# Eight cores, five layers of cross attention: narrow stages and normalisations in another order, an opening with one queue

## The chip, the cores and the metric

The kernel runs on all 8 cores of one Trainium2 chip (two dies of four cores). Each core works on 4 of the 32 sequences and nothing is exchanged. The metric is the device time in microseconds of the slowest core. Engines are named as in the profile: PE multiplies matrices, DVE, ACT and POOL work element by element, SP only issues transfers.

## The reference, cut to what matters

Tokens `x` are (32, 64, 256), a context `ctx` has the same shape. Four layers follow each other, each adding to `x`:

```python
# layer 0: two cross attentions with 16 heads of 128, then an MLP (exact gelu)
h = layer_norm(x); q, k, v = h @ wq + bq, ctx @ wk + bk, ctx @ wv + bv
k, v = concat(k, bias_k), concat(v, bias_v)          # one more key and value
x = x + softmax(q k^T / sqrt(128)) v @ wo + bo       # twice, with own weights
x = x + gelu(layer_norm(x) @ w_fc1 + b_fc1) @ w_fc2 + b_fc2
# layer 1: 32 query heads on 8 key heads of 8, added mask, residual, layer norm
# layer 2: channel attention; per sequence 64x64 maps over normed x and ctx,
#          a softmax over 256 channels, output map and residual
# layer 3: self attention and cross attention with 16 heads of 16 (multiplied
#          masks), an MLP (tanh gelu) with 1024 hidden units
```

## The kernel before

Each core holds its 256 tokens as two tiles (t = 0, 1) of 128 rows. Everything is float32. Where precision is wanted, each operand is the sum of a high and a low part (`split_high` on ACT writes `w_hi`, `split_low_part` on POOL or DVE writes `w_lo`), and `product` makes three matmuls out of one (L96 to L98).

The weights come as 23 blocks of 1 MB, each of four parts of 128x512. `fetch_block` lets SP issue block w as soon as the third block before it is used up. Blocks 0 and 1 are fetched part by part, in the order written in `start_up`; `HIGH_FIRST` and `LOW_FIRST` are the orders in which their parts are split. Blocks 0 to 15 each serve a pair of heads of the two wide attentions: `keys`, `queries`, `values`, `scores`, a softmax on DVE and ACT, `turn_weights`, `attend` and `output`, with the pair s overlapped with s - 1 and s - 2. `shift_values` on POOL subtracts the two rows of value biases that `fetch_values` has fetched, broadcast over 128 partitions (256 KB a pair).

Every engine has one program, in `build`, and works it off strictly in order; engines meet only at semaphores. The order in which calls stand there is therefore the schedule. After the wide attentions come the MLP (`mlp`), `grouped_attention` (stage two, 8 units), `channel_attention` (stage three, 4 units, two for each tile), `masked_attention` twice (n = 0: self attention, n = 1: cross attention; 4 units each), and the MLP again. The three of them are called the narrow stages: each unit is one tile of 128x512 scores that is masked (DVE), has its maximum taken (DVE) and subtracted (POOL), goes through `exponents` (ACT), is turned (PE), copied (`take_weights`, ACT) and multiplied by the values (PE).

A layer norm of a tile before: DVE adds the output to `x`, measures it (`bn_stats`, `bn_aggr`, variance + eps), POOL takes the power -0.5 (`invert_tile`, L278), DVE writes the normed rows (`normalise_tile`, L289), PE transposes them (`turn_tile`, L302) into one bank, ACT copies both halves of the columns with gain and shift (`take_tile_columns`, L356), and where the next matmuls use split operands DVE splits them (`split_tile_columns`).

`stay_warm` (L326) gives PE matmuls of the identity whose result nobody reads; they fill its waits. The order of PE after stage two, in words: `turn_rows(1)`, `query_bias`, `output(1)`, three warm matmuls, `scores_tensor(0)`; then in `channel_attention`:

```python
        for t in range(NT):
            turn_weights(t * HB)
            turn_weights(t * HB + 1)
            if t == 0:
                scores_tensor(pe, 1)
            attend(t * HB)
            attend(t * HB + 1)
            if t == 0:
                last_layer["keys_tensor"](pe)
                stay_warm(core, pe, 4, 8)
            else:
                last_layer["turn_first"](pe)
                stay_warm(core, pe, 4, 6)
```

## Time and profile before

| | us |
|---|---|
| median of 3 runs (lowest, highest) | 282.35 (282.14, 282.96) |
| the profiled execution, device time | 282.39 |
| its span on the slowest core (core 2) | 280.6 |
| spans of all cores | 277.0 to 280.6 |
| PE busy on core 2 | 257.2 (92% of the span) |
| DVE, ACT, POOL busy on core 2 | 163.9, 148.2, 149.5 |

The device time of the profiled execution is 1.8 us above its span, for what lies before the first and after the last instruction. PE is busy nearly all the time, but part of its work is warm matmuls, so its share says little in the narrow stages. On core 2 the wide attentions last until about 152 us, the first MLP until 171, stage two until 200, stage three until 214, self attention until 238, cross attention until 262, and the second MLP until the end.

### The profile page before, as it was taken

The page shows a single profiled execution, that of the slowest core. Times are in us where ns is not written, and L with a number is a line of the kernel's source. Part 1 is how long each engine was busy: PE and PEld are TensorE (multiplying, and loading weights), DVE is VectorE, ACT ScalarE, POOL GpSimd, SP SyncE. Part 2 cuts the span into 40 slices and gives each one's busy share as a digit, 9 for nine tenths or more (in the row PEclk, how much of TensorE's full clock was granted, in tenths as well). Part 3 has the DMA queues.
Part 4 walks back from the last instruction along what each step waited for, and adds up shares of the span by engine and source line. Part 5 has one row for each costly group of instructions (what it writes and reads, how often), then busy time and mean ns, then how long its engine had stood idle before and what let it go on. Part 6 is the DMA issues. An engine that isn't in the chain of part 4 may idle for free.

```text
span 280.6 us, 5945 instructions; the slowest of 8 cores (277.0 to 280.6 us)
## 1 busy us (share of the span) xinstructions
PE 257.2 (92%) x2316; PEld 234.0 (83%) x2316; DVE 163.9 (58%) x370; ACT 148.2 (53%) x329; POOL 149.5 (53%) x145
## 2 busy tenths in 40 slices
PE   7497999999997999999997999899989799889996
PEld 7486999999997889999987988699768678777895
DVE  2755555455456456455464794784674783594542
ACT  1355856656772477656645534473253682474431
POOL 0129987997774767787751692471110353648300
PEclk9779999999999999999999999999999999999999
DMA  6883995965775225543233030000300000400001
GB/s 101 251 302 97 311 301 179 216 224 207 228 230 190 86 103 192 184 155 111 99 114 128 2 149 0 2 1 4 133 16 2 0 2 2 149 2 0 4 0 37
DMA packets 8378, 31.69 MB, mean 113 GB/s; under 512 B 928, under 2 KB 1568, under 8 KB 5664
## 3 DMA queue, kind: packets, MB, share of 16 engines
q1 hardware_dynamic: 8064, 30.97, 33.8%
q10 hardware_dynamic: 288, 0.36, 1.1%
q8 instruction: 18, 0.29, 0.4%
q14 instruction: 8, 0.07, 0.1%
HBM read 31.07 MB, written 0.26 MB: 112 GB/s over the span
## 4 chain that ended last, share of the span: by engine, by line
PE 70%; DVE 13%; POOL 6%; ACT 4%; issue 3%; DMA 3%; SPq 0%; DVEq 0%; POOLq 0%; ACTq 0%
PE ps L96 14%; PE ps L97 12%; PE ps L98 12%; PE ps L595 6%; POOL w_lo L219 4%; PE ps L326 3%; DMA raw<-in_weights 3%; PE ps L575 3%; DVE score L1742 3%; PE ps L1088 2%; DVE narrow_top L1744 2%; DVE score L1734 2%; PE ps L1079 2%; PE ps L1629 1%; PE ps L1635 1%
## 5 line engine op out<-in xcount | busy, mean ns | idle before, releaser
L219 POOL TENSOR_TENSOR w_lo<-raw,w_hi 128x512 fp32r<-128x512 f32 x76 | 97.4, 1299 | 31.3 <-ACT w_hi L213 27.6
L213 ACT ACTIVATE w_hi<-raw 128x512 fp32r<-128x512 f32 x80 | 47.2, 627 | 2.4 <-DMA raw<-in_weights 2.0
L326 PE MATMUL ps<-ident 128*128 128x128 f32 x252 | 33.2, 278 | 0.0
L326 PEld LDWEIGHTS ps<-ident 128*128 128x128 f32 x252 | 30.4, 192 | 1.0 <-issue 0.7
L96 PE MATMUL ps<-h_hi,w_hi 128*128 128x256 f32 x96 | 28.0, 291 | 1.5 <-POOL w_lo L219 0.9
L278 POOL TENSOR_TENSOR rstd<-spread,minus_half 128x1 f32<-128x1 f32 x14 | 8.3, 592 | 39.3 <-DVE spread L258 39.3
L98 PE MATMUL ps<-h_hi,w_lo 128*128 128x256 f32 x96 | 27.3, 284 | 0.0
L97 PE MATMUL ps<-h_lo,w_hi 128*128 128x256 f32 x96 | 27.2, 283 | 0.0
L686 ACT ACTIVATE q<-ps,cols 128x256 f32<-128x256 f32 x32 | 13.4, 470 | 22.3 <-PE ps L98 22.3
L819 DVE SCALAR_TENSOR_TENSOR c_lo<-ps,cols,c_hi 128x256 fp32r<-128x256 f32 x32 | 14.0, 478 | 18.3 <-ACT c_hi L710 18.3
L814 DVE TENSOR_TENSOR v<-ps,value_shift 128x512 f32<-128x512 f32 x16 | 11.1, 691 | 22.8 <-PE ps L98 20.9
L96 PE MATMUL ps<-ctx_hi,w_hi 128*128 128x256 f32 x64 | 18.6, 290 | 4.2 <-DVE w_lo L219 3.0
L96 PE MATMUL ps<-w_hi,c_hi 128*128 128x256 f32 x64 | 19.3, 302 | 1.2 <-DVE c_lo L819 0.9
L96 PEld LDWEIGHTS ps<-h_hi,w_hi 128*128 128x128 f32 x96 | 18.4, 192 | 2.5 <-issue 1.4
L595 PE MATMUL ps<-weight_t,v 128*128 128x128 f32 x128 | 18.4, 287 | 1.3 <-ACT weight_t L701 1.3
L96 PE MATMUL ps<-w_hi,ctx_hi 128*128 128x256 f32 x64 | 19.6, 307 | 0.0
L595 PEld LDWEIGHTS ps<-weight_t,v 128*128 128x128 f32 x128 | 15.5, 191 | 3.6 <-ACT weight_t L701 3.1
L97 PE MATMUL ps<-w_lo,ctx_hi 128*128 128x256 f32 x64 | 18.4, 288 | 0.0
L97 PEld LDWEIGHTS ps<-h_lo,w_hi 128*128 128x128 f32 x96 | 18.4, 192 | 0.0
L98 PE MATMUL ps<-w_hi,ctx_lo 128*128 128x256 f32 x64 | 18.4, 287 | 0.0
L98 PEld LDWEIGHTS ps<-h_hi,w_lo 128*128 128x128 f32 x96 | 18.4, 191 | 0.0
L97 PE MATMUL ps<-ctx_lo,w_hi 128*128 128x256 f32 x64 | 18.2, 285 | 0.0
(174 smaller groups left out, 672.8 us busy)
## 6 DMA issues: line engine op xcount, KB each, us to landing
raw<-in_weights SPq DMA_DIRECT2D x21, 1024.0 KB, 5.3
values_raw<-in_value_rows SPq DMA_DIRECT2D x16, 256.0 KB, 6.5
raw<-in_weights SPq DMA_DIRECT2D x7, 256.0 KB, 8.6
row<-in_row SPq DMA_DIRECT2D x1, 512.0 KB, 8.9
row<-in_row SPq DMA_DIRECT2D x1, 384.0 KB, 7.8
row<-in_row SPq DMA_DIRECT2D x1, 288.0 KB, 6.2
raw<-in_weights ACTq DMA_DIRECT2D x1, 256.0 KB, 7.8
ctx_cols<-in_ctx_cols SPq DMA_DIRECT2D x1, 256.0 KB, 6.8
```

What stands on the lines that cost most here:

```text
L96: pe.matmul(out, sh, mh, start=start, stop=False)
L97: pe.matmul(out, sh, ml, start=False, stop=False)
L98: return pe.matmul(out, sl, mh, start=False, stop=stop)
L213: act.activation(core.w[w % RING][0][:, i, :], core.raw[w % RAW][:, i, :], ACT.Copy).then_inc(core.w_hi_done, 1)
L219: engine.tensor_tensor(lo[:, i, :], core.raw[w % RAW][:, i, :], hi[:, i, :].bitcast(F32), ALU.subtract).then_inc(core.apart_done.get((w, i ...
L326: pe.matmul(bank(core, at)[:, 0:P], core.ident[:], core.ident[:], start=True, stop=True)
L575: last = pe.matmul(bank(core, BANK_S)[b * SEQ:(b + 1) * SEQ, at:at + SEQ], q[s % 2][:, h, own], k[s % 2][:, h, keys_at], start=True, stop= ...
L595: last = pe.matmul(by_sequence[:, b], v[s % 2][:, b, h * HD:(h + 1) * HD], weight_t[s % 2][:, h, b].rearrange("p a q -> p (a q)"), start=T ...
L686: last = act.activation(q[s % 2][:, h, :], bank(core, BANK_Q)[:, h * TOK:(h + 1) * TOK], ACT.Identity, bias=col(core, "bq", s * HP + h))
L814: dve.tensor_tensor(v[s % 2][:], bank(core, BANK_V).rearrange("p (b n) -> p b n", b=HB), shift, ALU.add).then_inc(v_done, 1)
L819: last = dve.scalar_tensor_tensor(c[s % 2][1][:, h, :], bank(core, BANK_C)[:, h * TOK:(h + 1) * TOK], col(core, "bias_v", s * HP + h), c[s ...
L1742: dve.tensor_tensor(sc, sc, bias, ALU.add).then_inc(biased, 1)
```

## The change

**Opening.** SP issues all first transfers, in the order context columns, part (0,0), x, column vectors, identity, then (0,2), (0,1), (1,0), (1,1), (1,2), (0,3), (1,3). ACT issues one small transfer of the bias rows of pairs 0 and 1 on one partition; PE spreads them over the partitions with two matmuls against rows of +1 and -1, and ACT copies the result. The broadcast transfers of these two pairs and their work on POOL go. POOL now makes six of the eight low parts, DVE two. PE gets further matmuls of zeros.

**Normalisation.** The rows are only centred (`center_tile`, which waits for the mean), and the reciprocal deviation is put into a diagonal matrix (`scale_tile`); `turn_scaled_tile` is a plain matmul of the centred rows with it, so that turning and scaling are one step. The second half of the columns goes into another bank and is taken by DVE (`share_tile_columns`) beside ACT.

**Narrow stages.** In stage three, keys of the cross attention come ahead of the first turned weights, and the turn of LN3's first tile and the first keys and queries of the self attention come ahead of the last two units' products. In self attention the first tile's LN4, its queries for the cross attention (`take_queries(1, ...)`) and the turn of its rows come ahead of the second output; the rest of the second tile's normalisation (`second_add`) stands in the cross attention behind the first mask. Many warm matmuls go. The high and low splits of the second block of the first MLP come ahead of its normalisation.

```diff
-HIGH_FIRST = (0, 0), (0, 1), (0, 2), (1, 0), (0, 3), (1, 1), (1, 2), (1, 3)
-LOW_FIRST = (0, 0), (0, 1), (0, 2), (1, 1), (1, 2), (1, 3)
+HIGH_FIRST = (0, 0), (0, 2), (0, 1), (1, 0), (1, 1), (1, 2), (0, 3), (1, 3)
+LOW_FIRST = (0, 1), (1, 0), (1, 1), (1, 2), (0, 3), (1, 3)
...
+def center_tile(core, dve, n, t):
+
+    dve.wait_ge(core.gathered, step(n, t) + 1)
+    dve.tensor_scalar(core.rows[:, t, :], core.x[:, t, :], core.moments[:, n, t, 0:1], None, ALU.subtract).then_inc(core.centered, 1)
+
+
+def scale_tile(core, dve, n, t):
+
+    dve.wait_ge(core.rstd_done, step(n, t) + 1)
+    dve.tensor_scalar(core.diagonal[t][:], core.ident[:], core.rstd[:, n, t:t + 1], None, ALU.mult).then_inc(core.rows_done, 1)
...
+def turn_scaled_tile(core, pe, m, t):
+
+    pe.wait_ge(core.centered, NT * GAIN_OF[m] + t + 1)
+    pe.wait_ge(core.rows_done, NT * GAIN_OF[m] + t + 1)
+    own = slice(t * P, (t + 1) * P)
+    for c, target in enumerate((turned_bank(core)[:, 0, own], second_turned(core, m, t))):
+        last = pe.matmul(target, core.rows[:, t, c * P:(c + 1) * P], core.diagonal[t][:], start=True, stop=True)
+    last.then_inc(core.turned, 1)
...
+def share_tile_columns(core, dve, m, t):
+
+    dve.wait_ge(core.turned, NT * m + t + 1)
+    own, at = slice(t * P, (t + 1) * P), GAIN_OF[m] * CH + 1
+    dve.tensor_scalar(core.whole[:, 1, own], second_turned(core, m, t), col(core, "gain", at), col(core, "shift", at),
...
+    def first_shifts(pe):
+
+        pe.wait_ge(first_rows_in, 16)
+        pe.wait_ge(signs_done, 2)
+        for i in range(2):
+            last = pe.matmul(bank(core, BANK_C), signs[:, i, :], first_rows[:, i].rearrange("p s n -> p (s n)"), start=i == 0, stop=i == 1)
+        last.then_inc(shifts_made, 1)
+
+    def take_first_shifts(act):
+        act.wait_ge(shifts_made, 1)
+        for s in range(FIRST):
+            act.activation(value_shift[s][:], bank(core, BANK_C)[:, s * HP * HD:(s + 1) * HP * HD], ACT.Copy).then_inc(value_shift_done, 1)
+
     def gpsimd(pool):
+        for i in range(2):
+            pool.memset(signs[:, i, :], 1.0 - 2.0 * i).then_inc(signs_done, 1)
         invert(core, pool, LN1)
-        shift_values(pool, 0)
-        pool.wait_ge(core.h_lo_done, CH * (SPLIT_OF[TURN_LN1] + 1))
-        pool.wait_ge(core.w_lo_done, PARTS - 1)
-        for w, i in ((1, 1), (1, 2), (0, 3), (1, 3)):
+        for w, i in LOW_FIRST:
             split_low_part(core, pool, w, i)
...
             if boundary(s) and s > 0:
+                invert_tile(core, pool, LN2, 0)
                 split_low_part(core, pool, s + 2, 0)
-                for t in range(NT):
-                    invert_tile(core, pool, LN2, t)
+                invert_tile(core, pool, LN2, 1)
...
             if s == 1:
                 exponents(act, s - 1)
-                split_high(core, act, s + 1, 0)
                 take_queries(act, s)
                 take_weights(act, s - 1)
-                split_high(core, act, s + 1, 1)
+                split_high(core, act, s + 1, 0)
                 exponents(act, s)
                 take_attended(act, s - 1)
+                split_high(core, act, s + 1, 1)
...
-        stay_warm(core, pe, 5, 4)
+        third["query_bias"](pe, 0)
         turn_rows(1)
-        third["query_bias"](pe, 0)
         third["query_bias"](pe, 1)
         output(1)
-        stay_warm(core, pe, 5, 3)
         third["scores_tensor"](pe, 0)
-        stay_warm(core, pe, 5, 10)
+        pe.wait_ge(core.x_done, X_MLP0 + 3)
+        last_keys_tensor(pe)
+        stay_warm(core, pe, 5, 2)
...
+        turn_weights(0)
+        stay_warm(core, pe, 5, 3)
+        turn_weights(1)
+        attend(0)
+        attend(1)
+        scores_tensor(pe, 1)
+        stay_warm(core, pe, 4, 6)
+        last_layer["turn_first"](pe)
+        turn_weights(2)
+        await_first_tile(core, pe, TURN_LN3)
+        last_layer["keys_queries_tensor"](pe, 0, 0)
+        turn_weights(3)
+        last_layer["keys_queries_tensor"](pe, 1, 0)
+        attend(2)
+        attend(3)
...
-    WARM = (2, 2, 4, 2), (6, 4, 4, 2)
+    WARM = (0, 0, 4), (4, 4, 4)
...
         if n == 0:
-            await_first_tile(core, pe, TURN_LN3)
-            keys_queries_tensor(pe, 0, 0)
-            keys_queries_tensor(pe, 1, 0)
             values_tensor(pe, 0, 0)
-            turn_norm_tile(core, pe, TURN_LN3, 1)
+            pe.wait_ge(core.x_done, X_L2)
             scores(0)
+            turn_scaled_tile(core, pe, TURN_LN3, 1)
...
         else:
+            scores(0)
             values_tensor(pe, 1, 0)
-            turn_norm_tile(core, pe, TURN_LN4, 0)
+            turn_scaled_tile(core, pe, TURN_LN4, 1)
+            pe.wait_ge(v_done[1], 1)
             values_tensor(pe, 1, 1)
...
+        if n == 0:
+            output(0)
+            attend(2)
+            attend(3)
+            value_bias(1)
+            turn_scaled_tile(core, pe, TURN_LN4, 0)
+            turn_rows(1)
             await_first_tile(core, pe, TURN_LN4)
             queries_tensor(pe, 0)
...
+            output(1)
...
+        else:
+            take_queries(1, 0)
+            values_scalar(act, 1, 0)
+            take_tile_columns(core, act, TURN_LN4, 1)
+            take_queries(0, 1)
+            take_queries(1, 1)
+            exponents(0)
+            values_scalar(act, 1, 1)
...
+    def second_add(dve):
+
+        dve.wait_ge(o_made, NT)
+        add_tile_to_x(core, dve, 4, 1, BANKS_O[0][1])
+        dve.wait_ge(core.x_done, X_L2 + NT)
+        measure_tile(core, dve, LN4, core.x, 1)
+        gather_tile(core, dve, LN4, 1, 1e-5)
+        center_tile(core, dve, LN4, 1)
...
+    def lower_last(dve):
+
+        dve.wait_ge(shifted, 2 * UNITS - 1)
+        lower(dve, 1, UNITS - 1)
...
+        mask_scores(0)
         if n == 0:
...
+            scale_tile(core, dve, LN3, 1)
             dve.wait_ge(biases_done, 1)
...
+        else:
+            second_add(dve)
+        find_top(0)
+        if n == 1:
+            scale_tile(core, dve, LN4, 1)
+        mask_scores(1)
+        find_top(1)
...
                 invert(core, pool, CONTEXT)
+                for i in range(PARTS - 1):
+                    split_low_part(core, pool, MLP0_BLOCK + 1, i)
...
-                split_low(core, pool, MLP0_BLOCK + 1)
+                split_low_part(core, pool, MLP0_BLOCK + 1, PARTS - 1)
```

## Rows read from the trace of the kernel before

**Rows 1.** The page's first line.
```profile
span 280.6 us, 5945 instructions; the slowest of 8 cores (277.0 to 280.6 us)
```
**Rows 2.** Span and mean granted TensorE clock of a late and an early core.
```profile
core 2: 280.6 us, clock 0.988
core 3: 277.0 us, clock 0.999
```
**Rows 3.** Busy time of the engines by stretch, core 2, with granted clock (PEclk).
```profile
11.00:17.60 6.60, 5.93 (x27) 5.25 (x26) 5.74 (x13) 3.07 (x6) 1.58 (x2) 0.50 0.89 258
200.20:219.40 19.20, 17.64 (x129) 14.23 (x128) 12.75 (x40) 9.32 (x29) 3.50 (x5) 1.00 0.15 55
219.40:242.50 23.10, 20.34 (x234) 16.83 (x235) 14.60 (x33) 12.67 (x32) 9.72 (x11) 1.00 0.14 46
242.50:266.20 23.70, 21.86 (x260) 19.34 (x260) 16.03 (x34) 13.04 (x31) 13.56 (x13) 1.00 0.01 2
```
**Rows 4.** Timeline of the opening, core 2: start, us, engine, line, [idle before].
```profile
7.53 0.63 ACT L429 ACTIVATE ctx_hi<-ctx_cols 128x512 fp32r<-128x512 f32 x1 [4.61 <-DMA ctx_cols<-in_ctx_cols]
...
9.94 0.39 PE L96 MATMUL ps<-ctx_hi,w_hi 128*128 128x256 f32 x1 [2.98 <-DVE w_lo L219]
...
18.77 0.84 ACT L686 ACTIVATE q<-ps,cols 128x256 f32<-128x256 f32 x2 [2.85 <-PE ps L98]
...
20.30 5.19 POOL L219 TENSOR_TENSOR w_lo<-raw,w_hi 128x512 fp32r<-128x512 f32 x4 [4.95 <-ACT w_hi L213]
...
28.14 0.39 PE L96 MATMUL ps<-ctx_hi,w_hi 128*128 128x256 f32 x1 [1.19 <-POOL w_lo L219]
...
32.82 1.16 PE L595 MATMUL ps<-weight_t,v 128*128 128x128 f32 x8
```
**Rows 5.** Timeline between the two wide attentions, POOL and PE.
```profile
81.99 3.78 POOL L219 TENSOR_TENSOR w_lo<-raw,w_hi 128x512 fp32r<-128x512 f32 x3 [0.96 <-ACT w_hi L213]
...
90.71 0.36 PE L96 MATMUL ps<-h_hi,w_hi 128*128 128x256 f32 x1 [0.66 <-DVE h_lo L378]
```
**Rows 6.** Timeline of PE at the joints of the later stages.
```profile
163.02 0.36 PE L96 MATMUL ps<-w_hi,hidden_hi 128*128 128x256 f32 x1 [0.35 <-DVE hidden_lo L957]
...
200.15 1.13 PE L1330 MATMUL ps<-channel,rows 64*128 64x256 f32 x8
...
219.44 0.73 PE L1588 MATMUL ps<-apart,q 32*64 32x128 f32 x32 [0.36 <-ACT q L1688]
...
242.47 0.73 PE L1588 MATMUL ps<-apart,q 32*64 32x128 f32 x32 [0.70 <-ACT q L1688]
...
266.24 0.36 PE L96 MATMUL ps<-h_hi,w_hi 128*128 128x256 f32 x1
```
**Rows 7.** Timeline of ACT: the last exponents of self and of cross attention.
```profile
231.12 0.63 ACT L1692 ACTIVATE score<-score 128x512 f32<-128x512 f32 x1 [0.24 <-POOL score L1725]
...
254.21 0.63 ACT L1692 ACTIVATE score<-score 128x512 f32<-128x512 f32 x1 [0.24 <-POOL score L1725]
```
**Rows 8.** Timeline of DVE and POOL in self and cross attention.
```profile
220.24 0.69 DVE L1734 TENSOR_TENSOR score<-ps,masks 128x512 f32<-128x512 f32 x1 [1.79 <-PE ps L1588]
...
229.28 0.69 DVE L1744 TENSOR_REDUCE narrow_top<-score 128x8 f32<-128x512 f32 x1
...
243.20 0.69 DVE L1734 TENSOR_TENSOR score<-ps,masks 128x512 f32<-128x512 f32 x1 [2.38 <-PE ps L1588]
...
242.12 2.49 POOL L219 TENSOR_TENSOR w_lo<-raw,w_hi 128x512 fp32r<-128x512 f32 x2
```
**Rows 9.** Groups by line and shape, 171 to 266 us: busy us, mean ns of one.
```profile
L326 PE MATMUL ps<-ident 128*128 128x128 f32 x186 | 24.7, 280 | 0.0
...
L1742 DVE TENSOR_TENSOR score<-score,mask_bias 128x512 f32<-128x512 f32 x8 | 7.8, 975 | 0.2
...
L250 DVE BATCH_NORM_STATS2 stats<-x 128x6 f32<-128x256 f32 x10 | 4.3, 428 | 0.3
...
L289 DVE TENSOR_SCALAR rows<-x,moments,rstd 128x256 f32<-128x256 f32 x8 | 3.3, 412 | 2.7 <-POOL rstd L278 2.6
```

More of the change, by code:

```diff
@@ L116, in __init__ @@
         self.ident = sb("ident", [P, P])
+        self.diagonal = [sb(f"diagonal{t}", [P, P]) for t in range(NT)]
         self.raw = [sb(f"raw{i}", [P, PARTS, PART]) for i in range(RAW)]
@@ L612, in output, with zeros @@
         last.then_inc(o_made, 1)
+    def zeros(pe, times):
+        for _ in range(times):
+            pe.matmul(bank(core, BANK_T)[:, 0:P], weight_t[0][:, 0, 0], weight_t[0][:, 0, 0], start=True, stop=True)
     def tensor(pe):
@@ L769, in scalar @@
         take_weights(act, ALL_PAIRS - 1)
+        for i in range(2):
+            split_high(core, act, MLP0_BLOCK + 1, i)
         take_attended(act, ALL_PAIRS - 1)
@@ L1887, in _ @@
                 third["keys_tensor"](pe)
-                second["tensor"](pe, third)
+                second["tensor"](pe, third, last["keys_tensor"])
                 third["tensor"](pe, last)
@@ L1916, in _ @@
                 third["scalar"](act, 0)
-                third["scalar"](act, 1, lambda act: last["stand_apart_scalar"](act, 1, 1))
+                for x in range(2):
+                    last["stand_apart_scalar"](act, 1, x)
+                third["scalar"](act, 1, lambda act: take_tile_columns(core, act, TURN_LN3, 0))
                 last["scalar"](act, 0)
```

427 lines of the change are left out of this document (241 added, 186 removed).

## The prediction

> **What bounds the kernel now.** I read the spans of the cores first. The slowest core's span is 280.6 us [rows 1], but core 3 needs only 277.0 [rows 2]. Both do the same work, so the 3.6 us are lost somewhere on one of them. Then the stretches with the granted clock: on core 2 PE ran at 0.50 of full speed, its 1.2 GHz level, from 11.0 to 17.6 us, after an idle time of 2.98 us ahead of the first keys at 9.94, and at full speed in every other stretch shown [rows 3, 4]. Core 3's mean is 0.999, so the reader sees both where the cores part (the opening) and one cause. In the middle, pairs of heads follow each other with PE never idle; the change leaves them alone, so nothing is to be had there.
>
> Then the timelines. In the opening the last waits of PE are for POOL: its low splits start only at 20.30, and the third pair's keys wait for one until 28.14 [rows 4]. In the narrow stages PE looks busy (17.64 of 19.20 us, 20.34 of 23.10, 21.86 of 23.70 [rows 3]), but 186 of its instructions are warm matmuls [rows 9]; from their busy time of 24.7 us, of which successive ones overlap, I estimate that they fill some 20 us. The bound there is the order: the row of self attention's first scores at 219.44 waits for a chain through ACT, the one of cross attention at 242.47 too [rows 6]. Between them DVE works through four units, from 220.24 to 229.97, or 2.4 us each [rows 8].
>
> **The change part by part.** All places are on core 2's clock, so the sum is made against 280.6.
>
> *Opening.* Ahead of the first keys stand the landing of the context columns at 7.53, two ACT instructions of 0.63, one of DVE [rows 4]. The change puts two copies of 128x256 between ACT's two: 0.42 each, as the two for q, which take 0.84 [rows 4], so 0.9 later. One queue in order of use may bring the first two transfers sooner; the trace does not show by how much: nothing at the low end, 2.0 us if core 2 became like an early core at the high end. I take 0.9, so the first keys stay at 9.9. The two spreading matmuls and the zeros fill PE up to there, so I take it that the clock stays up. Then first scores come at 18.4 and not 20.1, because keys, values and queries of the first pair no longer run at half speed (5.93 us busy in that stretch [rows 3]; half of it, 3.0, is the most that can be won), less some 1.3 for eight groups of zeros and four plain matmuls where transposes were. POOL starts at about 12, with six splits of 1.3 (5.19 for four [rows 4]): 7.8 us, but each waits for its high part, the last ends near 22.3. It had ended at 25.5 and still had value biases ahead. Now ACT is late: the high part of block 2 stands behind q and the first turned weights, so its low part ends at 25.7, keys start there instead of 28.14, and the next high part stands behind the first attended values: the attend at 32.82 [rows 4] comes at 31.0. **Gain 1.8**; bounds 0 (ACT's order eats it) and 3.6 (the whole difference of the cores [rows 2]).
>
> *Second normalisation.* Three splits of POOL, 81.99 to 85.77 [rows 5], stand ahead of the first power; one of 1.26 now goes behind it. Centring (0.41 as the bound, L289 [rows 9]) hides behind POOL, the diagonal is half as wide. The turn comes 0.9 sooner, then keys wait for the split put back; the queries at 90.71 [rows 5] come at 90.05. **Gain 0.65** (0 to 1.0).
>
> *First MLP.* Ahead of it nothing: its norm ends in eight warm matmuls that stay, and they, not DVE, set its start. Inside, the wait of 0.35 at 163.02 [rows 6] goes with three of POOL's four splits. **Gain 0.4** (0 to 0.5).
>
> *Stage three.* Bias and output no longer stand with warm matmuls ahead of the first scores: they come when the normed rows are there, 198.1 against 200.15 [rows 6], 2.05 sooner. DVE gives part of it back: the second tile's normed rows stand behind more work, so the second tile's scores start 0.75 later than they could, and its tops stand behind `add_vector`, stats and centring. But the turn of LN3's first tile no longer waits for the last products: keys and queries are made between the turned weights. Self attention's first scores: products of the last units end at 212.9, values 0.9, so **213.8 against 219.44** [rows 6], 5.6 sooner.
>
> *Self attention.* DVE begins at 214.7 instead of 220.24 [rows 8], having the second tile's stats (0.43 [rows 9]) and centring ahead. Its four units are broken once: the second scores need the second tile's turn, copy, keys and queries, and DVE's own `stand_apart`; that costs about 1.3. A bias add beside POOL takes 0.975 in the mean [rows 9]. The last top ends at 225.7 instead of 229.97: 4.2 sooner. The last exponent, 231.12 before [rows 7], starts at 226.9. From it to cross attention's first scores were 10.7 us; now the second output, its sum, the turn of LN4 and the context's values are off that path, and I count 7.0 (product 0.6, row turns, output 0.9, sum and stats 1.3, power 0.7, diagonal, turn 0.45, column copy 0.45, queries 1.0, q 0.35, the rest waits between engines). **234.5 against 242.47** [rows 6], 8.0 sooner.
>
> *Cross attention.* Here the debt is paid. DVE has `second_add` between the first mask and the first top: sum, stats 0.43, two small ones, centring 0.41 [rows 9], 1.7 in all, and the diagonal behind the top; queued behind it are PE's turn, the second queries and scores. Queued behind that diagonal too is POOL: the bias of the output waits for it, then stand two splits of 2.49 together [rows 8], and only then the first subtraction. It comes at 243.7, five us behind its top. ACT then has the exponents, four copies of values, and four high splits in a row: its last exponent starts at 250.2 against 254.21 [rows 7]: 4.0 sooner. The tail is 10.1 us instead of 11.4 (the first output's sum and the second tile overlap better), and ends in the same warm matmuls. **The second MLP starts at 260.9 against 266.24** [rows 6], 5.3 sooner; all of stages three and four gain this much, bounds 3.0 and 8.5.
>
> Sum: 1.8 + 0.65 + 0.4 + 5.3 = 8.2. The profiled execution took 282.39 with a span of 280.6, which leaves 1.8 around it; 282.4 - 8.2 = **274.2**. The median of the runs, 282.35, is the same number.
>
> **Rules weighed.** On the opening: on core 2 the context columns landed at 7.53 with two queues busy [rows 4], and no row shows one queue. The Trainium skill, DMA: Bandwidth & Descriptors, section "Issuing engines are not separate DMA queues", says that transfers issued by different engines run on the same 16 DMA engines and interleave, and that several issuers save issue time only. By that rule merging them wins no bandwidth, only order; no run here shows it yet.
> On the clock: the row of 11.00 to 17.60 shows 0.50 after an idle PE [rows 3, 4]. The Trainium skill, TensorE: Matmul & The Clock Gate, Part 1, says that the clock falls to 1.2 GHz when PE has been idle and returns after sustained work; the trace agrees, and the rule speaks against a change that drops warm matmuls.
>
> **The rivals.**
> *Opening gives nothing.* The insertion on ACT, and block 2's late high part, cost what the clock gives; for it speaks that ACT waits for PE, which waits for a new transfer. 274.2 + 1.8 = 276.0. By the rule on queues above this is the likelier end of the opening.
> *Cross attention is not held by POOL and ACT.* If the two splits and the copies hide, the end is set by DVE's last subtraction, near 248.0, and the second MLP starts 2 us sooner: 272.2. Against it: the bias add cannot start before 239.
> *The clock falls in cross attention.* PE has nothing from 235.6 to 238.6, 3.0 us, as long as the gap ahead of 11.0 us. Values, queries and scores behind it, 2.4 us of work, double; POOL and ACT being late anyway hide most of it: 0.5 to 2.5 more, 274.7 to 276.7.
> *Slower than before: the clock falls early in stage three and stays.* Warm matmuls are fewer there from 200 to 242. PE was busy 17.64 + 20.34 = 38 us in these stretches [rows 3], about 10 of it warm; 28 us at half speed cost 28 more, of which I estimate that 6 fall into waits: 22, so 296. It decides from 14 us of work at half speed on. Against it: no wait in the new order there is longer than 1.3 us.
> *The change moves nothing.* The joints may be bound by something that a new order does not touch, the sum of DVE's work; DVE is busy 14.60 of 23.10 us in self attention [rows 3], so this is poor: 282.
>
> **How the numbers follow.** Forecast 0.54 (its own range 272.5 to 276), opening nothing 0.14, not held 0.13, clock in cross attention 0.10, clock early 0.05, nothing moved 0.04. The range leaves out the last two and the far ends of the bounds: low 270.5 (opening 3.6 and two more in cross attention), high 278.5 (opening 0 and narrow stages 3.0). Below and above 0.3%, about what a measurement of this kernel can tell from no change: faster 0.92, same 0.02, slower 0.06.
>
> **What would show it.** Full clock on core 2 from 11 to 17.6 us and an attend near 31; cores closer than 3.6 us; first scores (each less 2.9 for what came before) of stage three near 195.3, of self attention near 211, of cross attention near 231.6; POOL's first subtraction there late, behind two splits; the second MLP's first matmul near 258. Wrong would make it: the first keys later than 11, a granted clock of 0.50 anywhere behind 200, or the last exponent of cross attention bound by another engine than ACT.

## The result: 1.0% slower, and the profile after

The changed kernel takes 285.43 us (median; 284.67 to 285.65) beside 282.25 for the kernel before in the same comparison: a ratio of 1.0099, interval [1.0079, 1.0119]. In a second comparison (after_again below) it is 1.0082, [1.0057, 1.0107]. The prediction, 274.2 with a range from 270.5 to 278.5, was wrong, in its sign too.

The page's first line, and span and mean granted clock of two cores; they answer to [rows 1, 2].

```profile
span 283.7 us, 5876 instructions; the slowest of 8 cores (280.7 to 283.7 us)
```
```profile
core 0: 280.7 us, clock 0.987
core 3: 283.7 us, clock 0.982
```

The busy time by stretch on core 3 with the granted clock, between the joints that answer to those of [rows 3]: the columns are those of [rows 3].

```profile
11.00:17.60 6.60, 6.60 (x47) 6.60 (x47) 3.16 (x12) 1.67 (x4) 2.23 (x2) 1.00 0.93 334
201.30:217.80 16.50, 15.38 (x107) 11.77 (x106) 12.40 (x38) 9.54 (x28) 1.65 (x3) 1.00 0.19 65
217.80:239.10 21.30, 17.06 (x209) 13.29 (x209) 15.32 (x37) 11.70 (x28) 9.48 (x9) 1.00 0.00 1
239.10:269.30 30.20, 25.19 (x249) 21.83 (x249) 20.32 (x46) 12.27 (x28) 15.62 (x14) 0.83 0.12 36
```

Stage three is 16.5 us long (19.2 before), self attention 21.3 (23.1), and cross attention 30.2 (23.7), with the granted clock at 0.83 in the mean. The joints of PE by its timeline, for [rows 6]:

```profile
166.31 0.36 PE L98 MATMUL ps<-w_hi,hidden_hi 128*128 128x256 f32 x1 [1.05 <-DVE hidden_lo L1045]
...
201.34 1.14 PE L1424 MATMUL ps<-channel,rows 64*128 64x256 f32 x8
...
217.77 0.72 PE L1687 MATMUL ps<-apart,q 32*64 32x128 f32 x32
...
239.10 0.72 PE L1687 MATMUL ps<-apart,q 32*64 32x128 f32 x32
...
269.33 0.36 PE L98 MATMUL ps<-h_hi,w_hi 128*128 128x256 f32 x1
```

From joint to joint this makes, against core 2 before, two wins of 2.9 and 1.7 us and a loss of 6.5. The other cores lose some 3 us too, but partly in other places, so one core isn't enough. From the timelines of PE I took, on each of the 8 cores, the distances between fixed events, and their means over the cores: A, start to the first keys; B, from there to the attend of pair 1; C, from the attend of pair 7 to that of pair 8, across the second normalisation; D, from the attend of pair 15 to the MLP's second layer (its norm and its start); E, that second layer; F, to stage three's first scores; G, to those of self attention; H, to those of cross attention; I, to the second MLP's first output. The rest is the same in all kernels within 0.1 us in the mean. Numbers parted by a slash are the means of different sorts of cores: in H of those where the clock stayed up and those where it fell, in I of those where it fell briefly or not at all and those where it fell for longer (in the changed kernel core 6 with 29.0 and cores 3 and 4 with 30.2). The last column is the ratio to the time of the kernel before.

| kernel | A | B | C | D | E | F | G | H | I | of before |
|---|---|---|---|---|---|---|---|---|---|---|
| before | 8.6 | 22.3 | 18.6 | 15.2 | 8.1 | 29.1 | 19.2 | 23.0 | 23.8 | 1 |
| changed | 10.8 | 22.3 | 19.5 | 16.4 | 7.7 | 27.3 | 16.4 | 21.3/22.7 | 27.8/29.0/30.2 | 1.0099 |
| changed, again | 10.7 | 22.0 | 19.5 | 16.4 | 7.7 | 27.3 | 16.4 | 22.7 | 27.8/29.0 | 1.0082 |
| warm_cross | 10.4 | 22.3 | 19.5 | 16.4 | 7.7 | 27.3 | 16.4 | 21.3/22.7 | 27.8 | 1.0021 |
| warm_both | 10.3 | 22.0 | 19.5 | 16.4 | 7.7 | 27.3 | 16.4 | 21.3 | 27.8 | 0.9994 |
| first_high | 8.1 | 24.0 | 19.5 | 16.4 | 7.7 | 27.3 | 16.4 | 21.3 | 27.8 | 0.9996 |
| ports | 10.3 | 21.9 | 19.4 | 15.1 | 7.6 | 27.3 | 16.4 | 21.3/22.4 | 27.8/29.1/30.2 | 0.9974 |
| pool_order | 10.8 | 22.3 | 19.5 | 16.4 | 7.7 | 27.3 | 16.4 | 21.3 | 26.6 | 0.9976 |
| both_orders | 10.9 | 22.1 | 19.5 | 16.4 | 7.7 | 27.3 | 16.4 | 21.3 | 25.3 | 0.9923 |
| open_plain | 8.2 | 22.2 | 19.5 | 16.4 | 7.7 | 27.3 | 16.4 | 21.3 | 27.8 | 0.9964 |
| act_order | 8.2 | 20.7 | 19.5 | 16.4 | 7.7 | 27.3 | 16.4 | 21.3 | 27.8 | 0.9903 |
| norm_order | 10.4 | 22.3 | 18.8 | 15.0 | 7.6 | 27.3 | 16.4 | 21.3 | 27.8 | 0.9905 |
| all_parts | 8.1 | 21.9 | 18.8 | 15.0 | 7.6 | 27.3 | 16.4 | 21.3 | 25.3 | 0.9756 |
| all_act | 8.0 | 20.6 | 18.8 | 15.0 | 7.6 | 27.3 | 16.4 | 21.3 | 25.3 | 0.9722 |

The changed kernel loses in A (2.2), C (0.9), D (1.2), and I (4.0 to 6.4); it wins in E (0.4), F (1.8), G (2.8) and H (0.1 to 1.7).

**Opening.** The timeline of core 3 for [rows 4]:

```profile
4.47 3.78 PE L550 MATMUL ps<-first_rows,signs 1*128 1x512 f32 x4 [0.91 <-DMA first_rows<-in_value_rows]
...
8.17 3.36 PE L680 MATMUL ps<-weight_t 128*128 128x128 f32 x14
...
8.28 0.66 ACT L556 ACTIVATE value_shift<-ps 128x256 f32<-128x256 f32 x2 [3.76 <-PE ps L550]
8.82 1.32 ACT L217 ACTIVATE w_hi<-raw 128x512 fp32r<-128x512 f32 x2
...
11.18 0.56 PE L98 MATMUL ps<-ctx_hi,w_hi 128*128 128x256 f32 x1
11.54 0.41 PE L99 MATMUL ps<-ctx_lo,w_hi 128*128 128x256 f32 x1
11.75 0.42 PE L100 MATMUL ps<-ctx_hi,w_lo 128*128 128x256 f32 x1
11.97 0.41 PE L98 MATMUL ps<-ctx_hi,w_hi 128*128 128x256 f32 x1
...
16.62 0.28 PE L98 MATMUL ps<-w_hi,ctx_hi 128*128 128x256 f32 x1
16.74 0.28 PE L99 MATMUL ps<-w_lo,ctx_hi 128*128 128x256 f32 x1
...
26.79 0.63 ACT L217 ACTIVATE w_hi<-raw 128x512 fp32r<-128x512 f32 x1
...
27.50 1.26 POOL L223 TENSOR_TENSOR w_lo<-raw,w_hi 128x512 fp32r<-128x512 f32 x1 [1.44 <-ACT w_hi L217]
...
28.82 0.39 PE L98 MATMUL ps<-ctx_hi,w_hi 128*128 128x256 f32 x1 [0.84 <-POOL w_lo L223]
```

The spread takes PE 3.78 us; ACT's copies of it wait, and the first high split stands behind them; on PE the zeros stand behind the spread. So the first keys come at 11.18, not 9.94. At the other end the third block's keys come at 28.82 (28.14 before), behind POOL, which waits for ACT's high split, which stands behind the queries and the turned weights.

Two readings bear on what was to be won here. First, the two cores of the kernel before that the prediction compared: on its core 3 the first keys and the attend of pair 1 come at

```profile
7.48 0.39 PE L96 MATMUL ps<-ctx_hi,w_hi 128*128 128x256 f32 x1 [0.59 <-DVE w_lo L219]
...
28.90 1.16 PE L595 MATMUL ps<-weight_t,v 128*128 128x128 f32 x8
```

against 9.94 and 32.82 on core 2 [rows 4]. Of the 3.9 us between the cores at the attend, 2.5 lie ahead of the first keys, where the context columns landed later (their split starts at 5.47 and 7.53), and only 1.5 behind them, where core 2's clock was down; core 1, with a granted clock of 1.00 from 11.0 to 17.6 us, took 23.8 us there, longer than core 2's 22.9. Second, the speed of like matmuls. On core 3 of the changed kernel the first keys follow each other at 0.21 us until 13.9, although the granted clock is shown as 1.00 (at 0.50, on core 2 before, the distance was 0.21 too); from 16.4 on matmuls of the same shape follow each other at 0.12. On core 0 of the same execution the first keys too come at 0.12, nearly from the start:

```profile
10.90 0.28 PE L98 MATMUL ps<-ctx_hi,w_hi 128*128 128x256 f32 x1
11.01 0.28 PE L99 MATMUL ps<-ctx_lo,w_hi 128*128 128x256 f32 x1
```

**Normalisations.** DVE and POOL at the second normalisation and at the start of the first MLP, core 3:

```profile
86.73 1.27 DVE L320 TENSOR_SCALAR diagonal<-ident,rstd 128x128 f32<-128x128 f32 x1
...
90.29 0.28 DVE L320 TENSOR_SCALAR diagonal<-ident,rstd 128x128 f32<-128x128 f32 x1
...
86.65 1.26 POOL L223 TENSOR_TENSOR w_lo<-raw,w_hi 128x512 fp32r<-128x512 f32 x1
```
```profile
163.32 2.11 DVE L1043 CAST hidden_hi<-hidden 128x512 fp32r<-128x512 f32 x1 [0.37 <-ACT hidden L1032]
...
166.08 0.42 DVE L1043 CAST hidden_hi<-hidden 128x512 fp32r<-128x512 f32 x1
...
163.20 1.96 POOL L1578 MEMSET values<- 128x1088 f32 x2
```

The same instruction of DVE takes 0.28 us alone and 1.27 beside a split of POOL that began 0.08 us ahead of it; the cast takes 0.42 alone and 2.11 beside memsets. The one ends 0.1 us behind the end of the POOL instruction, the other 0.3 us behind that of the two memsets.

**Cross attention.** The second tile's scores of core 2 before, then PE, DVE and POOL on core 3 of the changed kernel, and stretches of its cores 3 and 0:

```profile
246.63 0.73 PE L1588 MATMUL ps<-apart,q 32*64 32x128 f32 x32 [0.78 <-DVE score L1734]
```
```profile
243.65 1.19 PE L335 MATMUL ps<-diagonal,rows 128*128 128x128 f32 x4 [2.76 <-DVE diagonal L320]
...
249.12 1.19 PE L1687 MATMUL ps<-apart,q 32*64 32x128 f32 x32 [0.87 <-ACT q L1792]
...
242.62 0.69 DVE L1876 TENSOR_REDUCE narrow_top<-score 128x8 f32<-128x512 f32 x1
...
243.58 1.27 POOL L443 TENSOR_TENSOR x<-x,row 128x512 f32<-128x512 f32 x1 [1.19 <-DVE diagonal L320]
244.80 2.95 POOL L223 TENSOR_TENSOR w_lo<-raw,w_hi 128x512 fp32r<-128x512 f32 x2
247.71 2.04 POOL L1852 TENSOR_TENSOR score<-score,narrow_top 128x512 f32<-128x512 f32 x2
```
```profile
243.00:246.00 3.00, 2.35 (x8) 2.12 (x9) 2.93 (x5) 0.81 (x2) 2.42 (x2) 0.50 0.30 126
246.00:249.00 3.00, 2.25 (x10) 1.86 (x8) 0.11 (x1) 0.71 (x3) 3.00 (x4) 0.50 0.00 0
249.00:252.00 3.00, 2.88 (x40) 2.58 (x41) 1.62 (x3) 2.05 (x6) 0.75 (x1) 0.50 0.00 0
```
```profile
220.00:224.00 4.00, 3.57 (x18) 3.11 (x17) 2.21 (x5) 1.26 (x4) 1.12 (x2) 0.70 0.00 0
...
243.00:246.00 3.00, 2.82 (x9) 2.49 (x10) 2.59 (x4) 0.81 (x2) 2.89 (x2) 0.50 0.01 3
246.00:249.00 3.00, 2.13 (x44) 1.79 (x43) 0.27 (x1) 1.30 (x4) 3.00 (x4) 0.95 0.00 0
```

The second tile's scores come 10.0 us behind the first tile's (4.2 before), POOL's first subtraction starts 4.4 us behind the end of the first top, and the clock is at its 1.2 GHz level in three rows, 9 us, on core 3 (first of the two blocks of stretches) and in one row on core 0 (second). Core 0 had a fall in self attention too, in the row from 220 to 224, and core 3 had none there. Ahead of it PE has two gaps with 0.7 us of work between them, here on core 0:

```profile
217.50 0.68 PE L335 MATMUL ps<-diagonal,rows 128*128 128x128 f32 x4 [1.04 <-DVE diagonal L320]
...
219.08 3.62 PE L1608 MATMUL ps<-whole,raw 128*128 128x128 f32 x16 [0.90 <-ACT whole L384]
```

### The profile page after: what moved, and what is told of

It is laid out like the page before. It is cut to its first block, busy times and chain, and to the rows that moved or that the text cites. A ratio compares the mean times of both kernels' runs of the same rounds, so it can differ in the third digit from the quotient of the medians.

```text
span 283.7 us, 5876 instructions; the slowest of 8 cores (280.7 to 283.7 us)
## 1 busy us (share of the span) xinstructions
PE 258.5 (91%) x2272; PEld 231.9 (82%) x2272; DVE 167.5 (59%) x390; ACT 145.7 (51%) x322; POOL 150.5 (53%) x146
## 4 chain that ended last, share of the span: by engine, by line
PE 76%; DVE 13%; ACT 4%; issue 4%; POOL 2%; DMA 1%; ACTq 0%
PE ps L98 13%; PE ps L99 12%; PE ps L100 12%; PE ps L658 6%; PE ps L353 4%; PE ps L638 3%; PE ps L1176 2%; PE ps L335 2%; PE ps L680 2%; PE ps L1732 1%; PE ps L1167 1%; PE ps L550 1%; PE ps L647 1%; DMA first_rows<-in_value_rows 1%; DVE x L449 1%
## 5 line engine op out<-in xcount | busy, mean ns | idle before, releaser
L223 POOL TENSOR_TENSOR w_lo<-raw,w_hi 128x512 fp32r<-128x512 f32 x78 | 100.3, 1301 | 34.8 <-ACT w_hi L217 31.4
L887 DVE TENSOR_TENSOR v<-ps,value_shift 128x512 f32<-128x512 f32 x16 | 11.0, 690 | 21.9 <-PE ps L100 21.9
L353 PE MATMUL ps<-ident 128*128 128x128 f32 x166 | 22.7, 286 | 0.0
L353 PEld LDWEIGHTS ps<-ident 128*128 128x128 f32 x166 | 21.0, 200 | 0.8 <-issue 0.7
L98 PE MATMUL ps<-w_hi,ctx_hi 128*128 128x256 f32 x64 | 19.0, 298 | 0.0
L99 PE MATMUL ps<-ctx_lo,w_hi 128*128 128x256 f32 x64 | 18.6, 291 | 0.0
L100 PE MATMUL ps<-ctx_hi,w_lo 128*128 128x256 f32 x64 | 18.5, 289 | 0.0
L99 PE MATMUL ps<-w_lo,c_hi 128*128 128x256 f32 x64 | 17.9, 280 | 0.0
```

Source lines behind the costliest of these rows:

```text
L98: pe.matmul(out, sh, mh, start=start, stop=False)
L99: pe.matmul(out, sh, ml, start=False, stop=False)
L100: return pe.matmul(out, sl, mh, start=False, stop=stop)
L223: engine.tensor_tensor(lo[:, i, :], core.raw[w % RAW][:, i, :], hi[:, i, :].bitcast(F32), ALU.subtract).then_inc(core.apart_done.get((w, i ...
L353: pe.matmul(bank(core, at)[:, 0:P], core.ident[:], core.ident[:], start=True, stop=True)
L887: dve.tensor_tensor(v[s % 2][:], bank(core, BANK_V).rearrange("p (b n) -> p b n", b=HB), shift, ALU.add).then_inc(v_done, 1)
```

## The experiments

All were timed in five rounds beside the kernel before; line numbers beyond the edits shift by a few.

**warm_cross.** Ten more calls of warm matmuls in the gap of 2.76 us.

```diff
             values_tensor(pe, 1, 0)
+            stay_warm(core, pe, 4, 10)
             turn_scaled_tile(core, pe, TURN_LN4, 1)
```

> The changed kernel with ten more warm matmuls in the cross attention, in the idle time of PE ahead of the turn of the second tile's normed rows (2.76 us on core 3, from 240.88). Theory (the idle time lets the clock fall, and the halved clock is what lengthens the stage on cores 3 and 4): granted clock 1.00 from 243 to 252 us on every core; from the first scores to the second MLP 27.5 us on every core instead of 30.2 on core 3 and 27.8 on core 0; the slowest core is then core 1, 0.3 shorter than its 282.4, time near 284.0, 1.4 below the changed kernel's 285.4. Rival (POOL's order sets the stage: its first subtraction comes at 247.7 behind the bias and two splits whatever PE does): the clock is full, but the second MLP starts no more than 0.3 us sooner on core 3; time 285.2.

Measured: 283.21 us, ratio 1.0021 [1.0001, 1.0041]. Granted clock 1.00 behind 243 us; I is 27.8 on every core. So the long fall costs 2.4 us on the cores that it strikes (30.2 less 27.8), that of core 6 1.2, and the short one at most 0.1: there the rival holds, and POOL hides it.

**warm_both.** The same, and warm matmuls in the gaps of 1.04 and 0.90 us of self attention.

```diff
             scores(0)
+            stay_warm(core, pe, 4, 4)
             turn_scaled_tile(core, pe, TURN_LN3, 1)
+            stay_warm(core, pe, 4, 3)
             await_columns(core, pe, TURN_LN3)
```

> The same ten warm matmuls, and four and three more in self attention, ahead of the turn of the second tile and behind it, where PE idles 1.04 and 0.90 us. Theory (cores 0, 1, 2, 5, 6 and 7 lose 1.6 us there because their clock falls at 220 us): first self scores to first cross scores take 21.3 us on all cores instead of 22.9 on six of them; the slowest is then core 3, time near 283.1. Rival (idle times as short as these have nothing to do with it): the six cores still show 0.6 to 0.7 from 220 to 224 and 22.9 us; same time as with the first edit alone.

Measured: 282.42 us, 0.9994 [0.9978, 1.0009]. H is 21.3 on all eight cores, and every core's mean clock is 1.000. The theory holds: the falls are gone. From the changed kernel's ratio, 1.0099 or 1.0082, it is 2.5 to 3.0 us, most of it clock; up to 0.7 may belong to the opening, which ended that much sooner in this profile without an edit there (A and B together 32.4, beside 33.1 and 32.7). Core 3 in the stretch that answers to 0.50 above:

```profile
243.00:246.00 3.00, 2.10 (x42) 1.48 (x40) 1.18 (x2) 0.89 (x3) 3.00 (x3) 1.00 0.00 0
```

**first_high.** One high split ahead of the copies, no zeros ahead of the first keys.

```diff
+                split_high(core, act, 0, 0)
                 wide["take_first_shifts"](act)
-                for w, i in HIGH_FIRST[:3]:
+                for w, i in HIGH_FIRST[1:3]:
...
-                zeros(pe, 7)
```

> The changed kernel with ACT's first high split ahead of the two copies of value biases, and without the seven calls of zeros behind the spreading matmuls. Theory (the opening's first keys wait for the spread, which takes PE 3.78 us, and for what is queued behind it on ACT and PE): first split at about 7.6 instead of 8.82, first keys at 9.2 instead of 11.18 on core 3, the attend of pair 1 1.5 us sooner (32.6 on core 3), time near 284.0. Rival (the opening is set further on, by POOL's low split of block 2 and ACT's order): first keys sooner, attend no more than 0.3 us sooner, time 285.2. Third outcome: PE idles and its matmuls stay slow longer, which gives back what is won.

Measured: 282.40 us, 0.9996 [0.9980, 1.0013]. First keys come 2.6 us sooner, but B is 1.7 to 2.0 longer. The attend of pair 1 comes at 32.1 in the mean over the cores beside 33.1 and 32.7 in the two profiles of the changed kernel: 0.6 to 1.0 sooner, less than the theory's 1.5. What is left of the gain in time is not the opening's: no core shows a fall of the clock in self attention in this profile, though nothing was changed there. So whether those gaps bring the clock down depends on more than the gaps. What takes the place of the wait, on its core 5:

```profile
10.18 2.07 PE L680 MATMUL ps<-weight_t 128*128 128x128 f32 x12
12.09 1.06 PE L335 MATMUL ps<-diagonal,rows 128*128 128x128 f32 x8
```

The diagonal was ready at 10.0; the turn waits for the zeros.

**ports.** POOL's split at the second normalisation back ahead of the first power; its memsets behind the bias of stage two.

```diff
-                invert_tile(core, pool, LN2, 0)
                 split_low_part(core, pool, s + 2, 0)
+                invert_tile(core, pool, LN2, 0)
                 invert_tile(core, pool, LN2, 1)
...
-                last["clear"](pool)
                 pool.wait_ge(core.turned, NT * (TURN_L1 + 1))
                 add_bias(core, pool, 3 * NT, "l1_bo")
+                last["clear"](pool)
```

> The changed kernel with POOL's split at the second normalisation put back ahead of the first power, and POOL's memsets of the last stage put behind the bias of stage two, so that neither runs beside the diagonal (1.27 us instead of 0.28) or beside the cast of the hidden values (2.11 instead of 0.43). Theory (a short DVE instruction waits out a POOL instruction beside it): diagonal 0.28, queries of the second attention 0.2 us sooner; the cast 0.43, the wait ahead of the first MLP's second layer 0.4 instead of 1.06; time 0.9 less, 284.5. Rival (DVE is slow for another reason, or another wait takes the place): durations or waits as before, time 285.4.

Measured: 282.21 us, 0.9974 [0.9953, 0.9994]. Diagonal and cast on its core 5:

```profile
86.73 0.29 DVE L320 TENSOR_SCALAR diagonal<-ident,rstd 128x128 f32<-128x128 f32 x1 [0.45 <-POOL rstd L282]
...
162.34 0.43 DVE L1043 CAST hidden_hi<-hidden 128x512 fp32r<-128x512 f32 x1 [0.37 <-ACT hidden L1032]
```

Both durations fall as the theory has it. The cast is worth all of D's loss, 1.2 us; the diagonal next to nothing (C 19.4), since the power now waits for the split instead. Part of the time won here is not of this edit: the clock fell in self attention on two cores only, and the opening ended 0.4 to 0.8 us sooner.

**after_again.** No edit.

> The changed kernel itself once more, beside the same runs of the kernel before as the three that follow, as their reference. It took 1.0099 of the kernel before; from first to first scores of self and cross attention it needed 22.9 us on six cores and 21.3 on two, and from there to the second MLP 27.8 and 30.2 us. If falls of the clock strike by chance of place in time, their number on the eight cores will be another one here, and the ratio may lie anywhere from 1.002 to 1.010; if they belong to the order, the ratio is 1.010 again.

Measured: 285.24 us, 1.0082 [1.0057, 1.0107]. The falls strike other cores: all eight in self attention, and the longer ones of cross attention three (0, 1 and 4, not 3, 4 and 6). The ratio stays; the cores change.

**pool_order.** On warm_both: POOL's subtractions first (its function now takes the first unit and the end).

```diff
-                add_bias(core, pool, 5 * NT, "l3_bo1")
-                split_low_part(core, pool, MLP1_BLOCK, 2)
-                split_low_part(core, pool, MLP1_BLOCK, 3)
-                last["gpsimd"](pool, 1)
+                last["gpsimd"](pool, 1, 0, 2)
+                add_bias(core, pool, 5 * NT, "l3_bo1")
+                split_low_part(core, pool, MLP1_BLOCK, 2)
+                last["gpsimd"](pool, 1, 2, 3)
+                split_low_part(core, pool, MLP1_BLOCK, 3)
```

> The changed kernel with the warm matmuls in both stages (0.9994 of before, 27.8 us from the first cross scores to the second MLP), and POOL's first two subtractions of the cross attention put ahead of the bias add and the two splits, the third ahead of the second split. Theory (POOL holds this stage: its subtractions come at 245.8, 4.4 us after the first top, and ACT's first exponent waits for them): the first subtraction comes right behind the first top, the first exponent at 245.1 instead of 246.9 on core 3, and the second MLP 1.5 us sooner (26.3 us behind the first scores); time 1.5 less, 280.9. Rival (the second tile's scores, 8.2 us behind the first ones, set the stage, and POOL only hides behind them): below 0.4 us.

Measured: 281.99 us, 0.9976 [0.9959, 0.9994]. On core 3 the subtraction starts 0.07 us behind the end of the top, and I falls by 1.2 on every core:

```profile
242.04 1.04 POOL L1855 TENSOR_TENSOR score<-score,narrow_top 128x512 f32<-128x512 f32 x1 [1.00 <-DVE narrow_top L1879]
```

The time falls by 0.4 us only, and the intervals of the two kernels overlap, so the time alone shows nothing; in the profiles the opening ended 0.8 us later on the mean core than in warm_both. The stage is the cleaner measure.

**both_orders.** On pool_order: the second tile's sum and norm first, and three calls of warm matmuls instead of ten.

```diff
+        if n == 1:
+            second_add(dve)
         mask_scores(0)
...
         else:
-            second_add(dve)
+            scale_tile(core, dve, LN4, 1)
         find_top(0)
-        if n == 1:
-            scale_tile(core, dve, LN4, 1)
```

> The kernel with POOL's new order, and with DVE's sum, stats and centring of the second tile ahead of the first mask, its diagonal ahead of the first top; the seven warm matmuls that this leaves no room for are taken out again. Theory (what stands in for the price of the deferred second tile is the distance between first and second cross scores, 8.2 us against 4.2 before): the second scores come 6.1 us behind the first, the first top 1.5 us later, the second MLP 25.0 us behind the first scores, 1.3 sooner than with POOL's order alone; time 279.6. Rival (the first tile's exponents are as critical as the second tile's scores): what the second tile wins the first one loses, time as with POOL's order alone.

Measured: 280.75 us, 0.9923 [0.9897, 0.9950]. The second scores come 6.2 us behind the first (8.2 without these edits), and I is 25.3, 1.4 less. The theory holds in the main: 2.0 us less between the tiles gave 1.4. Against the 23.8 of before 1.5 us remain.

**open_plain.** On warm_both: the edits of first_high, and these.

```diff
                 keys(pe, 0)
-                zeros(pe, 6)
...
                 values(pe, 0)
-                zeros(pe, 2)
                 queries(pe, 0)
```

> The changed kernel with the warm matmuls of both stages, ACT's first high split ahead of the copies of value biases, and no zeros behind the spreading matmuls at all. Theory (with the spread out of the way, the six calls of zeros behind the first keys hold up the turn, which came at 12.09 with its diagonal ready at 10.02, and two more hold up the queries): turn 2.6 us behind the first keys instead of 4.6, first scores 8.6 behind them instead of 10.5, the attend of pair 1 22.5 us behind them or less and near 30.6 in the mean over the cores (32.1 with the zeros); time 281.0. Rival (ACT's late high split of block 2 and POOL's low one set the opening's end): first scores sooner, the attend of pair 1 less than 0.4 us sooner than 32.1.

Measured: 281.78 us, 0.9964 [0.9937, 0.9991]. First keys at 8.2, B 22.2, the attend of pair 1 at 30.4 in the mean, 2.0 sooner than in warm_both. All of this is the earlier start: first scores come 9.4 us behind the first keys, not 8.6 as the theory has it (9.2 in warm_both), since the matmuls of 128x256 now stay at 0.21 us until 10.7 to 15.0, by core; so the zeros seem to have given part of their time back in speed. The median fell by 0.6 us only, and the two intervals overlap. In four of the twelve executions one core shows a mean clock of 0.994, where warm_both has 0.999 or more throughout, and these four are the slowest of the twelve (282.8 to 283.5 us). So the zeros may guard against a fall now and then; no trace was kept of such an execution. On core 5 the turn comes right behind the keys:

```profile
9.92 1.91 PE L335 MATMUL ps<-diagonal,rows 128*128 128x128 f32 x8
```

**act_order.** On open_plain: ACT's order of before in pair 1.

```diff
                 exponents(act, s - 1)
+                split_high(core, act, s + 1, 0)
                 take_queries(act, s)
                 take_weights(act, s - 1)
-                split_high(core, act, s + 1, 0)
+                split_high(core, act, s + 1, 1)
                 exponents(act, s)
                 take_attended(act, s - 1)
-                split_high(core, act, s + 1, 1)
```

> The kernel without zeros behind the spread (0.9964 of before, attend of pair 1 at 30.4 in the mean over the cores, 22.2 us behind the first keys), and on ACT the order of before in pair 1: the high split of the third block's first part ahead of the queries, that of the second ahead of the exponents. Theory (the queries put ahead of the split are paid with the third block's keys: POOL's low split waits 1.44 us for ACT, and the keys wait 0.84 for POOL): these keys 0.8 us sooner, the attend of pair 1 0.6 sooner, 21.6 behind the first keys; time 281.2 becomes 280.7. Rival (the block has not landed yet, or the queries are needed as early): attend within 0.2 us, or later.

Measured: 279.86 us, 0.9903 [0.9868, 0.9938]. B falls to 20.7, 1.5 less, more than the 0.6 expected. On core 3 the attend of pair 1 comes at 29.68, and POOL makes the low part without waiting for ACT:

```profile
22.57 1.27 POOL L223 TENSOR_TENSOR w_lo<-raw,w_hi 128x512 fp32r<-128x512 f32 x1
```

So the two high splits put later on ACT cost 1.5 us.

**norm_order.** On warm_both and ports: DVE's second tile first; the same swap at LN_MLP, ahead of the share.

```diff
+                center_tile(core, dve, LN2, 1)
+                scale_tile(core, dve, LN2, 1)
                 share_tile_columns(core, dve, m, 0)
                 split_tile_columns(core, dve, m, 0)
-                center_tile(core, dve, LN2, 1)
-                scale_tile(core, dve, LN2, 1)
```

> The changed kernel with the warm matmuls of both narrow stages (0.9994 of before), POOL's split ahead of the first power at the second normalisation and its memsets behind the bias of stage two, and in both normalisations DVE's centring and diagonal of the second tile ahead of its share of the first tile's columns and their split. Theory (at the second normalisation the second turn waits for a diagonal that stands behind four instructions of DVE for the first tile; 0.46 us of idle PE, and 0.31 more ahead of the queries): attend to attend across the second normalisation 18.9 us instead of 19.4 (18.6 before the change); last attend to second layer of the MLP 14.8 instead of 15.1; with the 1.2 us of the memsets 2.0 us less than 282.4, 280.4. Rival (the low part of the first tile, now later, is what the queries and the MLP wait for): the memsets' 1.2 us alone, 281.2.

Measured: 280.39 us, 0.9905 [0.9888, 0.9922]. C is 18.8 and D 15.0, both as before the change within 0.2 us. At the second normalisation the order gives 0.6, as expected; at the MLP 0.1 instead of 0.3.

**all_parts and all_act.** The edits above together, with both_orders; all_act has the one of act_order too.

> All parts together: opening without zeros behind the spread and with the first high split ahead of the copies, both normalisations in DVE's other order with POOL's split and memsets moved, warm matmuls in self attention, in cross attention second sum and diagonal first and POOL's subtractions first. If the parts add up: 280.75 with both orders, less 2.0 for the opening and 2.0 for normalisations and memsets, 276.8, 0.979 of before. If one of them only hid another's wait, or if an earlier wide part meets a transfer that is not there yet, 278 or more.

Measured: 276.02 us, 0.9756 [0.9735, 0.9777]. The parts add up, and a little more (0.979 was expected).

> All parts together, and ACT's order of before in pair 1. As for that order by itself: 0.5 us less than all parts without it, 276.3; by the rival no difference.

Measured: 275.27 us, 0.9722 [0.9701, 0.9744], the fastest of all, 2.8% below the kernel before. B is 1.3 less than without the edit. The two ratios' intervals overlap, so the difference in time is not sure.

## Why the prediction was wrong

It missed by 11.2 us (285.4 less 274.2). By its own steps, on core 3 against core 2 before:

**Opening, "gain 1.8": it lost 1.2.** The step that failed is "the two spreading matmuls and the zeros fill PE up to there". They filled it beyond. The spread was left without a price; it takes 3.78 us (four instructions of 1x512), and ACT's two copies, priced at 0.9, stand behind it. The zeros and plain matmuls were priced at 1.3; behind the first keys the zeros alone take 1.65 and 0.60. Nor did the clock bring its share. The prediction read the 3.6 us between cores 2 and 3 as one cause, the clock; 2.5 of them lay ahead of the first keys, in the landing of the context columns, so 1.5 at most was the clock's. And the profile's 1.00 was not full speed everywhere: on core 3 the zeros ahead of the first keys and these keys themselves ran at half speed, until 13.9 us. Behind the first keys the speed was full, but the zeros stand there, and first scores come 10.1 us behind the first keys, as on core 2 before. The rival "opening gives nothing" was nearer, and its reason, ACT's order, is a true one: act_order shows it to cost 1.5 us. The keys expected at 25.7 came at 28.82.

**Second normalisation, "gain 0.65": it lost 0.9.** "One of 1.26 now goes behind it" put that split beside the diagonal, which then takes 1.27 instead of 0.28. With the split back, C got shorter by 0.1 only: the larger part, 0.6, is that the second tile's diagonal stands behind the share and the split of the first tile (norm_order). The prediction followed the first turn and left the second one out.

**First MLP, "gain 0.4", "ahead of it nothing": it lost 1.2 and won 0.4.** The win is there (E). But the splits that were moved away pulled the memsets of the last stage, which stood behind them in POOL's queue, onto the first cast. Of a step that is moved, what moves up in its place was not looked at. The Trainium skill, GPSIMD Engine Reference, section 1, says that GpSimd shares its interfaces to SBUF with VectorE, with contention where DVE's instruction is in a two-port mode or has two inputs from SBUF. The traces agree in kind: 0.28 to 1.27, and 0.42 to 2.11. In which mode these two ran, no trace shows.

**Stage three, 5.6 sooner in two terms of 2.05 and 3.55: 1.8 and 2.9.** The mechanism is there, the size 0.9 too large; which wait inside the two terms takes the 0.9 wasn't looked at.

**Self attention, 2.4 sooner: 1.7 with the clock up, 0.1 to 0.6 with it down.** The prediction saw the size of the waits (none "longer than 1.3 us") and held them too short for the clock. In three profiles with the same order there (changed, again, first_high), gaps of 1.04 and 0.90 with 0.7 us of work between them were followed by a fall on six cores, on all eight and on none.

**Cross attention, 2.6 longer (234.5 to 260.9, 23.8 before): it was 4.0 longer, and 6.5 where the clock fell for long.** Here sits the largest part of the miss, 3.9 us. The debt was seen: POOL late behind the bias and two splits, and this is confirmed (pool_order, 1.2 us). Undersized was the term for the deferred second tile, "1.7 in all, and the diagonal behind the top": it set the two tiles' scores 8.2 us apart instead of 4.2, even with a full clock. With that distance cut to 6.2 the stage got 1.4 shorter (both_orders). Of the 4.0 at full clock this and POOL's order make 2.6. The rival "the clock falls in cross attention" was true, with 0.10 as its chance; its gap was put at 3.0 us and was 2.76, its price at 0.5 to 2.5 and was 2.4, 1.2 or next to nothing, by core. The fall early in stage three did not happen: its granted clock is 1.00.

In the slowest core's sum: opening 3.0, second normalisation 1.5, first MLP 1.3, stage three and the two attentions 5.4 (of these, cross attention 3.9) against what was forecast; 11.2 together. The corrected kernels show it from the other side: with these places mended all_act takes 0.9722 of the kernel before, 275.3 us. What stays open: why the short gaps of self attention bring the clock down on some cores and in some executions only, what takes the 0.9 us in stage three, and the remaining 1.5 us of cross attention; each part of the change by itself on the kernel before wasn't tried.

## What to carry to other kernels

When a step is moved, draw every queue again: what takes its place may meet a neighbour that it never met, and here 1.96 us of memsets cost 1.2. When a tile is deferred to shorten a chain, price the distance that opens between the two tiles, not only the instructions deferred: here 2.0 us less of it gave back 1.4. When two cores differ, take the difference apart by stretches before one cause gets all of it. And if warm matmuls go, read each gap that is left on every core, since which cores pay differs between executions.

## What the runs showed of the hardware

A short instruction of DVE beside one of POOL lasted until just past POOL's end: a diagonal of 128x128 1.27 us instead of 0.28, a cast of 128x512 2.11 instead of 0.42, the second beside memsets, which read nothing.

The granted clock went to 0.50 behind a gap of 2.76 us on all eight cores, and on six behind gaps of 1.04 and 0.90 us; there the same code kept 1.00 on the two others. With warm matmuls in the gaps it stayed at 1.00 on every core (warm_both). The Trainium skill, TensorE: Matmul & The Clock Gate, Part 1, has the clock fall when PE idles; the gap of 2.76 us agrees.

In the opening of core 3 the granted clock was shown as 1.00 while matmuls of 128x256 followed each other at 0.21 us, as at 0.50 on core 2 before; on cores 0 and 7 of the same execution they did so at 0.12.

On one queue in order of use the split of the context columns started at 3.3 to 3.9 us on the eight cores, before at 5.4 to 8.0. The first weight part's split, once nothing stood ahead of it (first_high), started at 5.4 to 7.8, mean 6.6, before at 5.9 to 8.5, mean 7.1. So what was put first came 3 us sooner, and the next transfer little: this agrees in kind with the Trainium skill, DMA: Bandwidth & Descriptors, "Issuing engines are not separate DMA queues", by which transfers of several issuers run on the same engines and interleave.
